# Three edges' tiles that carry their node rows and their bias, and layer 3 by groups of eleven tiles

## What was changed

- Wide layers: a tile holds 127 edges instead of 128, and its last slot fetches an extra row of the table, the bias; half the root of the degree is loaded from HBM into the last partition of the one-hot tile. The block's own rows are turned straight into the banks where the edges' sums are accumulated. The two bf16 bias matmuls, the copy `ownT` and VectorE's addition are gone; the relu reads the sums with scale 2. The sums take six matmuls instead of five. The sums and the products have two buffers each.
- Layer 3: four blocks form a group of eleven tiles of 128 edges (instead of twelve). A tile's one-hot covers one block or two. There are 440 gathers and 19 matmuls per group.
- Setup and layer 0: the group's edge lists are gathered and turned in layer 0's first steps (which are unrolled to 16 steps), the setup finds the groups' first edges, and the cutting of roots and biases into bf16 pieces is gone. Layer 0 keeps its tiles and stores the roots in one transfer per four blocks instead of three.

The core of the diff:

```diff
-SPAN = ((0, 360), (150, BN), (365, BN))
+SPAN = ((0, 365), (150, BN), (365, BN))
...
+GT = 11
+GN = UNROLL * BN
+GROUPS = NB // UNROLL
+ROOM = GT * P
+TILE_BLOCKS = ((0, 1), (0, 2), (0, 2), (0, 2), (1, 2), (1, 2), (2, 2), (2, 2), (2, 2), (3, 1), (3, 1))
+HOT_AT = [sum(n for _, n in TILE_BLOCKS[:k]) * BP for k in range(GT + 1)]
+FIRST_TILES = 6
...
+                            sp.dma_start(tab[N:N + 1, :], vec.rearrange("(a f) -> a f", a=1)).then_inc(s_load, 16)
...
+                        c(dve.tensor_scalar(bias_row[:, :], part[:, :], float(LIVE), float(N), ALU.is_equal, ALU.mult))
...
-                        c(dve.tensor_copy(src_slot[:, :, :].rearrange("p b g -> p g b"), s[:, :, :]))
+                        c(dve.tensor_scalar(src_slot[:, :, :].rearrange("p b g -> p g b"), s[:, :, :], bias_row[:, 0:1], None,
+                                            ALU.add))
...
-                p_own = ps(name + "_p_own", [P, 1024], ph)
-                p_z = ps(name + "_p_z", [P, 512 if narrow else 1024], ph)
+                p_sum = ps(name + "_p_sum", [P, 2, 2, 512], ph)
+                p_z = ps(name + "_p_z", [P, 2, 512 if narrow else 1024], ph)
                 s_ix = sem(name + "_index_ready", ph)
...
-                                             root_tab[bass.ds(b.round, 1), :, b.slot * BN:(b.slot + 1) * BN]
-                                             .rearrange("r k n -> (r k) n")).then_inc(s_own[b.slot], 16)
+                            r = b.back(2)
+                            if r.has():
+                                if r.from_(2):
+                                    sp.wait_ge(s_mm, r.n - 1)
+                                if r.static and r.n < 2:
+                                    sp.wait_ge(s_cp, 2)
+                                sp.dma_start(oh[LIVE:P, r.par, 0:BN],
+                                             root_tab[bass.ds(r.n * COLS, COLS), :].rearrange("(a c) p -> a (c p)", a=1)
+                                             ).then_inc(s_rt[r.par], 16)
                             if narrow and b.slot == 3 and b.back(11).has():
                                 store_narrow(b.back(11))
...
 
                         def step(t):
-                            if t.has():
-                                dve.wait_ge(s_mm, t.n + 1)
-                                dve.wait_ge(s_twice, t.n + 1)
-                                if t.from_(2):
-                                    dve.wait_ge(s_z, t.n - 1)
-                                for lo, hi, bank in ((0, HALF // COLS, 0), (HALF // COLS, BP, 512)):
-                                    ins = dve.tensor_tensor(
-                                        hidT[:, t.par, :, lo:hi],
-                                        p_sum[:, bank:bank + (hi - lo) * COLS].rearrange("f (p c) -> f c p", c=COLS),
-                                        ownT[:, t.par, :, lo:hi], ALU.add)
-                                ins.then_inc(s_T, 1)
...
-                        def own_rows(b):
-                            hold(pe, s_own[b.slot], (b.round + 1) * (PARTS + 16))
-                            if b.from_(1):
-                                hold(pe, s_twice, b.n)
+                        def group(b):
+                            hold(pe, s_own[b.slot], (b.round + 1) * PARTS)
                             for c in range(COLS):
-                                pe.matmul(p_own[:, c * P:c * P + BP], own[:, b.slot, c * H:(c + 1) * H],
-                                          ident[0:BP, 0:BP], is_transpose=True, start=c * P % 512 == 0, stop=False)
-                            for lo, hi in ((0, COLS - 1), (COLS - 1, COLS)):
-                                mm = pe.matmul(p_own[:, lo * P:hi * P].rearrange("f (c p) -> f c p", p=P)[:, :, 0:BP],
-                                               bias9[:, layer, :], roots[:, b.slot, lo * BP:hi * BP],
-                                               start=False, stop=True)
-                            mm.then_inc(s_turn, 1)
-
-                        def sums(b):
+                                k = int(c >= BANKS[1][0])
+                                at_c = (c - BANKS[k][0]) * P
+                                pe.matmul(p_sum[:, b.par, k, at_c:at_c + BP], own[:, b.slot, c * H:(c + 1) * H],
+                                          ident[0:BP, 0:BP], is_transpose=True, start=at_c == 0, stop=False)
                             hold(pe, s_oh, b.n + 1)
                             hold(pe, s_g[b.slot], (b.round + 1) * 16 * G)
-                            if b.from_(1):
-                                hold(pe, s_T, b.n)
-
-                            parts = ((1, 1, HALF, BN), (0, 0, 0, HALF), (1, 0, HALF, SPAN[0][1]),
-                                     (0, 1, SPAN[1][0], HALF), (1, 2, SPAN[2][0], BN))
-                            for k, (bank, g, lo, hi) in enumerate(parts):
-                                out_at = 512 * bank + lo - HALF * bank
-                                oh_at = at[g] + lo - SPAN[g][0]
-                                mm = pe.matmul(p_sum[:, out_at:out_at + hi - lo], rows[:, b.slot, g, :],
-                                               oh[:, b.par, oh_at:oh_at + hi - lo], start=k < 2, stop=k > 2)
+                            hold(pe, s_rt[b.par], (b.round2 + 1) * 16)
+                            for g, (lo, hi) in enumerate(SPAN):
+                                for k, (first, last) in enumerate(BANKS):
+                                    mm = pe.matmul(sum_bank(b.par, k, lo // COLS, hi // COLS), rows[:, b.slot, g, :],
+                                                   hot(b.par, g)[:, first:last, :],
+                                                   start=False, stop=g == G - 1)
                             mm.then_inc(s_mm, 1)
 
                         def product(b):
                             hold(pe, s_act, b.n + 1)
-                            if b.from_(1):
-                                hold(pe, s_post, b.n)
+                            if b.from_(2):
+                                hold(pe, s_post, b.n - 1)
                             for c in range(COLS):
-                                mm = pe.matmul(p_z[0:BP, c * F:(c + 1) * F], hidT[:, b.par, c, :], Wt[:, :],
+                                mm = pe.matmul(p_z[0:BP, b.par, c * F:(c + 1) * F], hidT[:, b.par, c, :], Wt[:, :],
                                                start=True, stop=True)
                             mm.then_inc(s_z, 1)
...
-                        def twice(b):
-                            hold(act, s_turn, b.n + 1)
-                            if b.from_(2):
-                                hold(act, s_T, b.n - 1)
-                            act.mul(ownT[:, b.par, :, :], chunks(p_own), 2.0).then_inc(s_twice, 1)
-
                         def step(t):
                             place_indices(act, t.back(-3), idx, s_ix, s_g)
-                            if t.back(-2).has():
-                                stage(t.back(-2))
-                            if t.back(-1).has():
-                                twice(t.back(-1))
+                            if t.back(-3).has():
+                                stage(t.back(-3))
                             if t.has():
-                                hold(act, s_T, t.n + 1)
-                                act.activation(hidT[:, t.par, :, :], hidT[:, t.par, :, :], ACT.Relu).then_inc(s_act, 1)
+                                hold(act, s_mm, t.n + 1)
+                                if t.from_(2):
+                                    hold(act, s_z, t.n - 1)
+                                for k, (first, last) in enumerate(BANKS):
+                                    ins = act.activation(hidT[:, t.par, first:last, :], sum_bank(t.par, k), ACT.Relu,
+                                                         scale=2.0)
+                                ins.then_inc(s_act, 1)
                             o = t.back(2)
...
+                        for k in range(GT):
+                            pool.indirect_dma_start(
+                                out=rows[:, r.slot, k, :], out_offset=None, in_=yn_tab,
+                                in_offset=bass.IndirectOffsetOnAxis(ap=idx[:, r.slot, k:k + 1], axis=0)
+                                ).then_inc(s_g[r.slot], 16)
...
+                    def weighted(r):
+                        dve.wait_ge(s_sc, r.n + 1)
+                        if r.from_(2):
+                            dve.wait_ge(s_mm, r.n - 1)
+                        dve.wait_ge(s_g[r.slot], (r.round + 1) * 16 * GT)
+                        for lo, hi in ((0, FIRST_TILES), (FIRST_TILES, GT)):
+                            n = hi - lo
+                            dve.tensor_tensor(
+                                rowx[:, r.par, lo:hi, :].rearrange("p k (c f) -> p k c f", f=C),
+                                rows[:, r.slot, lo:hi, :].rearrange("p k (a f) -> p k a f", a=1)
+                                .broadcast_to([P, n, COLS, C]),
```

(62 more changed lines are left out.)

632 lines of the change are left out of this document (381 added, 251 removed).

## The computation

```python
def _gcn_conv(x, src, dst, norm, w, b, n):
    h = x @ w
    msg = norm[:, None] * h[src]
    return jax.ops.segment_sum(msg, dst, num_segments=n) + b
...
# every node is also its own source, with weight 2;
# norm = dinv[src] * weight * dinv[dst]
h = jnp.maximum(_layernorm(x, axis=-1), 0.0)
x = x + _L0_gnn_ref(h, edge_index, edge_weight, ...)
h = jnp.maximum(_layernorm(x, axis=-1), 0.0)
x = x + _L1_gnn_ref(h, edge_attr_16, ..., src, dst, edge_type_90)
```

## Baseline

| | |
|---|---|
| time, median of three runs | 3534.36 us |
| time of the profiled execution | 3541.74 us |
| span of the profiled execution | 3539.6 us |
| PE busy | 2688.1 us, 76% |
| GpSimd (POOL) busy | 2467.0 us, 70% |
| VectorE (DVE) busy | 2271.4 us, 64% |
| ScalarE (ACT) busy | 1517.5 us, 43% |
| mean traffic | 92 GB/s |

### One profiled run, no edit

The page is one execution under the profiler, slowest core; times in us unless marked ns, Lnnn a source line. Parts: engine busy times, 40 slices in busy tenths (PEclk is TensorE's granted clock), DMA queues, the critical chain, the costliest instruction groups (busy, mean ns, idle before and its releaser), DMA issues. The chain is left out here.

```text
span 3539.6 us, 79976 instructions
## 1 busy us (share of the span) xinstructions
PE 2688.1 (76%) x17203; PEld 2269.6 (64%) x17203; DVE 2271.4 (64%) x5478; ACT 1517.5 (43%) x4527; POOL 2467.0 (70%) x2473
## 2 busy tenths in 40 slices
PE   1448888888999999989999999634334347777776
PEld 0438888887788888868888887533333336566665
DVE  8964445444666666655555555355566568888887
ACT  3104444444344433333333333455555535555555
POOL 1637777775777777757777777577777757777776
PEclk9999999999999999999999999755555559999999
DMA  5223333333777777755555555211111111111111
GB/s 106 56 61 85 90 92 93 95 90 99 192 202 201 202 203 204 205 164 135 136 135 136 139 135 135 45 18 17 18 18 18 18 16 17 17 16 17 16 17 17
DMA packets 296155, 325.02 MB, mean 92 GB/s; under 512 B 173243, under 2 KB 199624, under 8 KB 296047
## 3 DMA queue, kind: packets, MB, share of 16 engines
q1 hardware_dynamic: 192409, 191.86, 20.3%
q0 software_dynamic: 78208, 80.61, 14.7%
q10 hardware_dynamic: 25494, 52.07, 3.8%
HBM read 193.78 MB, written 131.30 MB: 92 GB/s over the span
## 5 line engine op out<-in xcount | busy, mean ns | idle before, releaser
L1046 POOL DMA_INDIRECT l_rows<-t,l_idx x960 | 954.3, 994 | 421.5 <-issue 343.3
L1046 POOL DMA_INDIRECT l_rows<-y_narrow,l_idx x960 | 932.0, 971 | 353.9 <-issue 266.5
L1285 PE MATMUL l_acc<-l_rowx,l_oh 128*125 128x80 f32 x1920 | 381.7, 354 | 488.0 <-DVE l_s L1239 442.6
L1563 PE MATMUL l_p_sum<-l_oh,l_rows 128*128 128x315 f32 (+4 forms) x3200 | 706.0, 367 | 4.5 <-DMA l_rows<-t,l_idx 4.2
L1285 PEld LDWEIGHTS l_acc<-l_rowx,l_oh 128*125 128x125 f32 x1920 | 337.2, 261 | 533.8 <-issue 532.5
L1046 POOL DMA_INDIRECT rl_rows<-h_and_dot,rl_idx x480 | 488.0, 1017 | 171.1 <-issue 138.7
L1598 ACT ACTIVATE l_ownT<-l_p_own 128x625 f32<-128x625 f32 x320 | 222.1, 694 | 827.8 <-DVE l_hiddenT L1515 737.6
L1515 DVE TENSOR_TENSOR l_hiddenT<-l_p_sum,l_ownT 128x310 f32<-128x310 f32 (+1 forms) x640 | 279.7, 478 | 446.7 <-PE l_p_sum L1563 441.5
L1563 PEld LDWEIGHTS l_p_sum<-l_oh,l_rows 128*128 128x128 f32 x3200 | 500.6, 191 | 101.7 <-issue 7.7
L1193 DVE TENSOR_TENSOR l_rowx<-l_rows,l_scalars 128x240 f32<-128x240 f32 x320 | 131.0, 409 | 480.4 <-DMA l_rows<-y_narrow,l_idx 456.5
L1503 DVE TENSOR_SCALAR l_oh<-nodes,l_scalars 128x360 f32<-128x360 f32 (+2 forms) x960 | 431.3, 503 | 12.3 <-ACT l_scalars L1592 12.3
(11 more groups left out here) (194 smaller groups left out, 4029.3 us busy)
## 6 DMA issues: line engine op xcount, KB each, us to landing
l_own<-t SPq DMA_DIRECT2D x320, 280.0 KB
t<-l_post SPq DMA_DIRECT2D x160, 280.0 KB
t<-l_post ACTq DMA_DIRECT2D x160, 280.0 KB
l_rows<-y_narrow,l_idx POOLq DMA_INDIRECT x960, 2.4
l_rows<-t,l_idx POOLq DMA_INDIRECT x960
l_own<-t SPq DMA_DIRECT2D x320, 32.5 KB
rl_rows<-h_and_dot,rl_idx POOLq DMA_INDIRECT x480, 2.5
h_and_dot<-l_h SPq DMA_DIRECT2D x40, 166.0 KB
```

The source lines that it names most:

```text
L1046: pool.indirect_dma_start(out=rows[:, b.slot, g, :], out_offset=None, in_=tab, in_offset=bass.IndirectOffsetOnAxis(ap=idx[:, b.slot, g:g + ...
L1285: mm = pe.matmul(acc[0:BP, t.par, 0:BC], oh[:, t.slot, g, :], rowx[:, t.par, g, :], start=g == 0, stop=g == G - 1)
L1563: mm = pe.matmul(p_sum[:, out_at:out_at + hi - lo], rows[:, b.slot, g, :], oh[:, b.par, oh_at:oh_at + hi - lo], start=k < 2, stop=k > 2)
```

## On the chip

Run time went down by 4.5%.

The changed kernel takes 3382.7 us (median of four runs, 3367.05 to 3389.08), the kernel before 3536.37 us in the same comparison (3534.35 to 3544.5). The ratio is 0.9551, with a 95% interval of 0.9522 to 0.958: 153.7 us or 4.5% less.

What follows compares the result with a forecast made beforehand. TensorE was taken to bound the wide layers, with GpSimd's gathers the next floor there and the pace of layer 3. 3534 us - 70 (wide layers) - 51 (layer 3) + 13 (additions) = 3426 us, range 3385 to 3490.

Steps and rivals of the forecast that it cites:

- TensorE set the pace of the wide layers before: Wide layers: TensorE bounds the 320 blocks at 4.2 us each, one matmul group following another, a period of 4.19 us.
- what leaves VectorE and ScalarE: Wide layers: work taken off these two engines was not the bound and brings nothing by itself.
- GpSimd's floor: Wide layers: three gathers of 1.27 us each need 3.80 us a block, the next floor just below TensorE's period.
- TensorE's period of 3.96 us: Wide layers: 4.19 us falls by 0.37 us without bias matmuls and grows by 0.14 us for twelve sum passes.
- 70 were forecast: Wide layers: the shorter TensorE period of 3.96 us saves about 70 us over 320 blocks.
- layer 3 at 51 us: Layer 3, paced by gathers: forty fewer at 1.27 us save 51 us; a group's other work fits in 13.9 us.
- 13 us of additions: Added lane gathers before layer 0, about 4 us; setup gather and count, 3; lists and tile preparation in layers 0-3, some 6.
- The strongest way to the other side: Wide layers: root row load landing 7 us after sums two blocks back; block 4.6 us, kernel about 3616 us.

## Afterwards

### Why the prediction was right or wrong

The forecast was 3426 us with a range of 3385 to 3490 us; the median of 3382.7 us lies 2.3 us below the range (the four executions took 3367.05 to 3389.08 us), and the saving of 153.7 us is 1.4 times the 108 us forecast.

**The main cause.** Before the change TensorE's instructions set the pace of the wide layers (4.23 us a block over 1352.2 us), and the two bias matmuls for each block were part of that work. With these two matmuls left out and nothing else changed, the kernel took 3430.22 us instead of 3541.02 us. These 110.8 us are 72% of the 153.7 us that the whole change brought; in the profiled executions the two wide layers took 98.6 us less of the 133.4 us that they lost in all. The third of GpSimd's three gathers for each block, left out in the kernel before, changed nothing (3538.49 us, one run); left out after the change, it saved 85.6 us. So the change moved the pace from TensorE to GpSimd.

**Right:** TensorE set the pace of the wide layers before, and what leaves VectorE and ScalarE brought nothing by itself that shows. Two kernels bear on the second: the changed kernel with each one-hot tile written as one flat run instead of five pieces, which has the double buffers and no addition or copy, and the kernel before without the bias matmuls, which has the addition and the copy. Their wide layers took 1253.7 and 1253.6 us. The first profile is the shortest of its four executions and the second the longest, so an agreement to 0.1 us is chance, and a difference of some 20 us in either direction isn't excluded.

**Right in number, partly by luck:** the forecast put GpSimd's floor, the time of three gathers, at 3.80 us a block, and the stage took 3.81. It had this from layer 3, where a gather lasted 963 ns. In the wide layers of the kernel before the gathers lasted 994 ns (953.21 us for 959), which with the same 0.30 us of idle time between them makes 3.9 us a block; that they would shorten to 950 ns with the change was not foreseen.

**Wrong, TensorE's period of 3.96 us.** The period is the time from one block's sums (the matmuls of the gathered rows) to the next block's; a pass is one of the two records that each f32 matmul leaves. The forecast took the bias matmuls out at 0.37 us, from their start to that of the next group, and added 0.14 us for twelve passes of the sums instead of ten. Both terms were mis-sized. The first is read with these lines of the kernel before; the matmuls that turn the block's own rows stand ahead of the bias matmuls:

```profile
1805.29 0.70 PE L1544 MATMUL l_p_own<-ident,l_own 125*128 125x125 f32 x5
...
1805.91 0.11 PEld L1547 LDWEIGHTS l_p_own<-l_roots,bias 9*128 9x128 bf16 x2 [0.16 <-issue]
...
1806.28 1.17 PEld L1572 LDWEIGHTS l_p_z<-W,l_hiddenT 128*125 128x125 f32 x10 [0.26 <-issue]
```

From the start of the own rows (1805.29) to the products by the layer's weights (1806.28) it was 0.99 us; with the bias matmuls left out alone it was 0.53 us, and the idle time of 0.16 and 0.26 us in the weight loads on either side of them was gone. From the products to the next sums it fell from 1.12 to 1.02 us. So the period fell from 4.19 to 3.62 us, by 0.57 us and not 0.37. Twelve passes took less time than ten, 1.90 us from their start to the next group (1802.12 to 1804.02) against 2.08 us before (1803.21 to 1805.29). The weight loads' busy time of 1.85 us for ten had been read as 0.185 us for one; but the products' ten passes, with only 16 columns each, took 1.12 us from their start to the next group, so a pass with its load can take as little as 0.11 us. Why ten passes had taken 2.08 us is not shown. TensorE therefore needed 3.49 us, not 3.96, and GpSimd's floor bound. The saving in the wide layers was 133 us where 70 were forecast.

**Not foreseen: shorter gathers.** Of the 133 us, 34.9 are not TensorE's. From 1600 to 2000 us the wide layers' gathers lasted 984 ns on average with the bias matmuls left out alone, and 950 ns in the changed kernel; over both layers it was 979 and 950 ns. With the one-hot tiles written as flat runs again, everything else as changed, the gathers lasted 983 ns (986 over both layers), 0.036 us more for each of 960, which makes 35 us, and the wide layers took those 34.9 us more; the median of the kernel rose by 26 us. The Trainium skill (SBUF — State Buffer, Who interferes with whom) says that a VectorE operation in a two-port mode which is issued first shuts GpSimd out of the shared ports for its whole length, and names `tensor_scalar` among those that can enter it. The runs agree: the quick form of the widest one-hot (536 ns) came with long gathers, the slow one (750 ns) with short ones.

**Wrong, layer 3 at 51 us.** Forty gathers fewer at 1.27 us were right (50.7 us), but the 440 that stayed lasted longer, 1.31 us from start to start, which takes back 19 us: from the first gather to the last it was 607.5 us and became 576.1. The time ahead of the first gather fell by 5.1 us (21.8 to 16.7 us) and that behind the last grew by 2.9 us. In sum 33.5 us. In the changed kernel, the gathers beside VectorE's addition to X lasted 1.15 to 1.24 us (22 of 22, from 2300 to 2620 us). When this addition and the product with the inverse roots of the degree ahead of it read their second input from PSUM, every gather beside them lasted 0.95 us (none of 23 over 1.0 us), but others became longer, and a gain in time is not shown. That VectorE's operations on whole groups, with two inputs in SBUF, are the reason for the 1.31 us is argued from this and not shown. The same section of the Trainium skill says that `tensor_tensor` with both inputs in SBUF contends with GpSimd's reads; it also infers that generating descriptors isn't held up by it. The first part agrees with these traces. They don't test the second: a gather reads its index tile from SBUF, and the traces don't tell that read from the descriptors' generation.

**Wrong, 13 us of additions.** Setup and layer 0 became 4.1 us shorter together, in spite of the added gathers and list steps. In the setup GpSimd's busy time grew from 92.7 to 99.7 us and VectorE's fell from 206.8 to 201.7 us, while the length stayed (247.7 and 247.6 us); what absorbed the additions is not shown. The relational layer, of which the forecast said nothing, took 3.4 us less, also unexplained.

**The strongest way to the other side,** a late load of the half roots that would stretch a block to 4.6 us, did not come: TensorE waited for it 9 times, 2.8 us in all.

### What to carry to other kernels

When a small group of matmuls is cut, its own stretch from start to start is only the least that it costs: here 0.37 of the 0.57 us that went with it. Look for idle time in the weight loads on either side, which can go too. Don't divide the busy time of overlapping weight loads by their number; a nearby group of short passes tells what a pass costs. Ask which engine is next once the first one is quicker than forecast, and read its cost in the stage in question. And where GpSimd's gathers set the pace, choose VectorE's forms by what they do to a gather: here a one-hot that ran 0.2 us longer made the kernel 26 us faster.

### What the runs showed of the hardware

An idle time told as "issue" can hide a wait. In the kernel before, each block's first gather started 0.83 to 0.89 us after ScalarE had placed its index tile, in over nine blocks of ten, and the profile booked nearly all GpSimd idle time as issue; yet a third fewer gathers left the time as it was. One block:

```profile
1803.52 0.18 ACT L1057 COPY l_idx<-src_slot 128x3 int32 x1
...
1804.60 0.95 POOL L1046 DMA_INDIRECT l_rows<-t,l_idx  x1 [0.62 <-issue]
```

With two gathers in the changed kernel the stretch from index tile to gather was the same 0.83 to 0.89 us, the idle time was longer (1.24 us), and the profile named the wait.

What VectorE reads, and in which form, decides how long a gather takes: 0.945 us undisturbed, up to 1.43 us beside products with two inputs in SBUF, 1.05 to 1.12 us on average beside flat f32 `tensor_scalar` operations.
